# The wide rotary projection of the last layer, rebuilt with rotary partners on one row, products on VectorE and the weights loaded in groups

## Chip, cores and metric

One Trainium2 chip; the program runs on 1 core. The metric is the device time of one execution in microseconds (us), lower is better.

## What is computed

A chain of four layers (attention and feed-forward each) over 4096 tokens of 256 features. The part that matters here is the projection of the last layer: queries, keys and values from the normalised tokens, and the rotary turn of queries and keys. Cut from the reference:

```python
# 8 query heads, 4 key heads, head size D = 128, hidden 256
def _rotate_half(x):
    x1, x2 = (x[..., :x.shape[-1] // 2], x[..., x.shape[-1] // 2:])
    return jnp.concatenate((-x2, x1), axis=-1)
...
q = q * cos + _rotate_half(q) * sin
k = k * cos + _rotate_half(k) * sin
```

In the program each layer's tensors are features by tokens: feature f of a head and feature f + 64 are rotary partners.

## The kernel before

The program is a row of stages, one after the other, each a class `Stage` with buffers of its own, and a barrier of all engines at its end. Nothing of one stage runs beside another. Stage names (`n3`, `p3`, `a3`, ...) stand in front of the buffers' names; the profile leaves the digit out, so `p_Q` is the buffer `Q` of any of the four projections `p0` to `p3`. Only `p3` is changed: it lies between `n3`, which writes the normalised tokens transposed (`xnT`), and the attention `a3`.

`p3` is `project_stage` with `rope` set, 12 tiles (J = 12: 8 query heads and 4 key heads, 128 features each) and 512 value columns. It works through 8 chunks of 512 tokens (CH = 512), two to a turn of a hardware loop. Each number is held as two parts of type float32r, a high part and a rest, and a product takes the three pairs `PAIRS` of parts, times two halves of the 256 input features: 6 matmuls to a tile of 128 x 512. For each chunk:

- ScalarE casts `xT` to the high part `x0` (L443), VectorE subtracts for the rest `x1` (L500). This "split" of chunk n+1 stands ahead of chunk n's tiles on both engines.
- TensorE makes tile j in `Q[j % 2]` (L416, 6 matmuls), then turns tile j-1 by a matmul with the permutation matrix `perm` into `R` (L406, a full float32 matmul, two instructions in the trace).
- ScalarE copies `Q` to `qs` with the query scale (L475). GpSimd multiplies `qs` by the cosine into `tc` (L545). VectorE multiplies `R` by the sine into `ts` (L514) and adds `tc` and `ts` into `fin` (L518). SyncE stores `fin` (L383).
- At the end of the chunk TensorE makes the values `V` (L427, 48 matmuls of 256 columns in 4 groups), ScalarE copies each group (L484), SyncE stores them in 4 transfers (L386).

`project_stage` itself stays as it is in the changed program (`p0`, `p1` and `p2` use it). The lines that set the order in it:

```python
# SyncE, chunk n = 2i + u
if more:
    sp.wait_ge(x_ready, n + 1)
    load(i + 1, u)
for j in range(J):
    sp.wait_ge(ready, n * J + (j + 1 + credits))
    sp.dma_start(qk_out(i, u, j), part[:, j] if parts else fin[:, j % 2]).then_inc(tile_stored[j % 2], 16)
sp.wait_ge(v_copied, (n + 1) * VS + 2)
...
# VectorE, tile m
dve.wait_ge(r_ready, m + 1)
half = sin[:, u * CH:(u + 1) * CH]
link(dve.tensor_tensor(ts[:, k], RP[k][:], half, ALU.mult))
dve.wait_ge(cos_ready, m + 3)
dve.tensor_tensor(fin[:, j % FS], tc[:, k], ts[:, k], ALU.add).then_inc(f_ready, 1)
# ScalarE, tile m, ahead of its copy of Q to qs
act.wait_ge(f_ready, m + 1)
act.wait_ge(cos_ready, m + 1)
```

So the load that SyncE issues at the head of chunk n is that of chunk n+2. At the start the whole weight (128 x 2 x 2048 numbers, 2 MiB), `perm`, the two tables and two chunks of tokens are loaded; the weight is split in one cast (L487) and one subtraction (L528), and TensorE waits for both.

Of the kernel before, what the change touches and what calls it, by code (L numbers as in the profile page):

```python
# [23 lines left out]
P = 128  # L24
B, S, D = 4, 1024, 256
TOK = B * S
CH = 512
KC = D // P
TT = CH // P
# [4 lines left out]
PAIRS = [(0, 0), (0, 1), (1, 0)]  # L34
# [51 lines left out]
def one(ap, i):  # L86

    return ap[bass.ds(i, 1)]
# [212 lines left out]
def project_stage(nc, name, consts, xnT, w, q_tiles, k_tiles, v_cols, q_scale, qk_out, v_out, rope=None, parts=False):  # L301
# [6 lines left out]
    st = Stage(nc, name)  # L308
    with st.ctx:
        J = q_tiles + k_tiles  # L310
        NW = J * P + v_cols
        VB = v_cols // 256
        VS = TT * VB // 2
        VD = len(v_out(0, 0))
        xT = st.sb("xT", [P, 2, KC, CH])
        xs = [st.sb(f"x{k}", [P, 2, KC, CH], F32R) for k in range(2)]
        wf = st.sb("wf", [P, KC, NW])
        wt = [st.sb(f"w{k}", [P, KC, NW], F32R) for k in range(2)]
        FS = J if parts else 2
        QS = J if parts and not rope else 2  # L320
        qs = st.sb("qs", [P, QS, CH])
        if rope:
            perm = st.sb("perm", [P, P])
            cos = st.sb("cos", [P, S])
            sin = st.sb("sin", [P, S])
            tc = st.sb("tc", [P, 2, CH])
            ts = st.sb("ts", [P, 2, CH])
            RP = [st.ps(f"R{k}") for k in range(2)]
        if parts:
            part = st.sb("part", [P, FS, 3, CH], BF16)  # L330
            rest = st.sb("rest", [P, FS, CH])
        if rope or not parts:
            fin = st.sb("fin", [P, FS, CH])
        else:
            fin = qs
        vs = st.sb("v", [P, 2, TT, v_cols])
        QP = [st.ps(f"Q{k}") for k in range(2)]
        VP = [st.ps(f"V{k}") for k in range(2)]
        consts_in = st.sem("consts_in")
        x_in = [st.sem(f"x_in{u}") for u in range(2)]  # L340
        wh_ready = st.sem("wh_ready")
        w_ready = st.sem("w_ready")
        x_free = st.sem("x_free")
        xh_ready = st.sem("xh_ready")
        x_ready = st.sem("x_ready")
        q_ready = st.sem("q_ready")
# [3 lines left out]
        f_ready = st.sem("f_ready")  # L350
        hi_ready = st.sem("hi_ready")
# [4 lines left out]
        v_ready = st.sem("v_ready")  # L356
        v_copied = st.sem("v_copied")
        v_stored = [st.sem(f"v_stored{u}") for u in range(2)]
        dve_self = st.sem("dve_self")
        assert J % 2 == 0  # L360
        terms = [(c, a, b) for c in range(KC) for a, b in PAIRS]
        block = st.ctx.enter_context(nc.Block())
# [170 lines left out]
        @block.gpsimd  # L533
        def _(pool):
            pool.sem_inc(cos_ready, 2)
            pool.sem_inc(v_copied, 2)
            if not rope:
                return
            with pool.Fori(0, B) as i:
                for u in range(2):  # L540
                    for j in range(J):
                        m, k = (i * 2 + u) * J + j, j % 2
                        pool.wait_ge(q_copied, m + 3)
                        pool.wait_ge(f_ready, m + 1)
                        pool.tensor_tensor(tc[:, k], qs[:, k], cos[:, u * CH:(u + 1) * CH], ALU.mult).then_inc(cos_ready, 1)  # L545

# [1663 lines left out]
def build_layers(nc, a, out):  # L2212

    def scratch(name, shape, dt=F32):
        return nc.dram_tensor(name, shape, dt).ap()
# [10 lines left out]
    def head_major(ap):  # L2226

        return lambda i, u: [(t, t + 1, one(ap, i)[:, :, u * CH + t * P:u * CH + (t + 1) * P, :].rearrange("b c p n -> p b c n"))
                             for t in range(TT)]
# [5 lines left out]
    xnT = xnT_rows.rearrange("(c p) t -> p c t", p=P)  # L2235
    g = scratch("g", (TOK, D))
# [19 lines left out]
    def qk_parts(i, u, j):  # L2256
# [5 lines left out]
                  rope=(a["perm16"], a["cos16"], a["sin16"]), parts=True)  # L2262
# [19 lines left out]
    NQ, NK = 8, 4  # L2282
    q3, k3 = scratch("q3", (B * NQ, P, S)), scratch("k3", (B * NK, P, S))
    v3, o3 = scratch("v3", (B, NK, S, P)), scratch("o3", (B, NQ, S, P))
    update_stage(nc, "n3", a, tiles(x2), x_out=tiles(x3), xnT=xnT, o_in=token_major(on), w_o=a["wo2"], o_chunks=KC, g_in=tiles(g))

    def qk3(i, u, j):
        dst = one(q3, i * NQ + j) if j < NQ else one(k3, i * NK + (j - NQ))
        return dst[:, :, u * CH:(u + 1) * CH].rearrange("b p t -> (b p) t")
    project_stage(nc, "p3", a, xnT, a["w3"], NQ, NK, NK * P, float(np.float32(1.0 / np.sqrt(128.0))), qk3, head_major(v3),  # L2290
                  rope=(a["perm128"], a["cos128"], a["sin128"]))
    attention_stage(nc, "a3", a, q3.rearrange("(u h) p s -> u h p s", h=NQ // NK), k3, v3.rearrange("b k s n -> (b k) s n"),
                    o3.rearrange("b (k h) s n -> (b k) h s n", h=NQ // NK), B * NK, NQ // NK, 1, P, True)
    swiglu_stage(nc, "f3", xnT, a["wg3"], a["wu3"], a["wd3"], tiles(g))
# [5 lines left out]
def shape_constants():  # L2300

    bf = mybir.dt.np(BF16)
    eye, ones = np.eye(P, dtype=np.float32), np.ones((P, P), np.float32)
    c = {"ident": eye, "identb": eye.astype(bf), "ones": ones, "tri": np.triu(ones),
         "mask": (np.triu(ones, 1) * NEG).astype(bf), "maskT": (np.tril(ones, -1) * NEG).astype(bf),
         "iota": np.tile(np.arange(8, dtype=np.float32), (P, 1))}
    for dh in (16, 128):
        half = dh // 2
        inv = (np.float32(1.0) / np.float32(10000.0) ** (np.arange(0, dh, 2, dtype=np.float32) / np.float32(dh))).astype(np.float32)
        angle = np.arange(S, dtype=np.float32)[:, None] * inv[None, :]  # L2310
        feature = np.arange(P) % dh
        perm = np.zeros((P, P), np.float32)
        for p in range(P):
            if feature[p] < half:
                perm[p + half, p] = -1.0
            else:
                perm[p - half, p] = 1.0
        c[f"perm{dh}"] = perm
        c[f"cos{dh}"] = np.ascontiguousarray(np.cos(angle)[:, feature % half].T)
        c[f"sin{dh}"] = np.ascontiguousarray(np.sin(angle)[:, feature % half].T)  # L2320
    return c


# [34 lines left out]
```

## Time and profile before

| | us |
|---|---|
| device time, median of 3 runs | 4505.31 |
| lowest, highest run | 4503.14, 4505.93 |
| the profiled execution: span of its records | 4508.3 |
| PE, DVE, ACT, POOL busy in that span | 3632.4, 2219.4, 1696.1, 547.6 |
| stage `p3`, first load issued | at 3101.04 |
| stage `p3`, last store of values issued | at 3405.54 |

The profiled execution has no time of its own beside its span, which is 3.0 us (0.07%) above the median of the runs. PE is TensorE's matmuls, PEld its weight loads, DVE VectorE, ACT ScalarE, POOL GpSimd, SP (SPq) SyncE's queue. The ends of matmuls are modelled, so matmuls that follow each other overlap in the rows: their pace is read from the starts. A releaser (`<-`) is what an engine's idle time ended on.

### The profile page before, as it was taken

The numbers are of one execution on the slowest core, as the hardware profiler recorded it, in microseconds if no ns is written. First come the engines' busy times: TensorE is split into PE (matmuls) and PEld (weight loads), VectorE is DVE, ScalarE is ACT, GpSimd is POOL, SyncE is SP. The second block draws the span as 40 slices with busy tenths as digits, with TensorE's granted clock in tenths as the row PEclk, the third lists the DMA queues.
The fourth block names the chain that finished last, engine by engine and source line by source line (L and its number), as shares of the span: only waits on it lengthen the run. The fifth ranks groups of instructions, "written<-read, shape, count | busy, mean of one in ns | idle before, by whom it ended". The sixth has DMA issues, their size and how long they took to land. (4 is left out here: it accounts for less than half of the span.)

```text
span 4508.3 us, 67855 instructions
## 1 busy us (share of the span) xinstructions
PE 3632.4 (81%) x22248; PEld 2558.4 (57%) x22248; DVE 2219.4 (49%) x4112; ACT 1696.1 (38%) x2820; POOL 547.6 (12%) x382
## 2 busy tenths in 40 slices
PE   5798956699998545679999839936997999998978
PEld 4687844344443444544444326624666888887867
DVE  3233246677775640557777500035775666664201
ACT  3333324255555221345555502212323444443321
POOL 0011212300000000010000020021441111111210
PEclk9899977799999776779999959967998999999999
DMA  5321154734551133793455152255333222221145
GB/s 192 106 73 51 42 192 170 136 46 61 66 67 30 53 61 124 242 204 45 63 65 67 27 185 81 94 195 182 135 131 104 81 62 81 81 63 57 40 131 150
DMA packets 457627, 454.87 MB, mean 101 GB/s; under 512 B 103485, under 2 KB 377600, under 8 KB 455952
## 3 DMA queue, kind: packets, MB, share of 16 engines
q1 hardware_dynamic: 454352, 444.39, 37.4%
q0 software_dynamic: 3072, 7.83, 0.5%
q8 instruction: 121, 1.98, 0.2%
q14 instruction: 82, 0.67, 0.1%
HBM read 265.20 MB, written 187.48 MB: 100 GB/s over the span
## 5 line engine op out<-in xcount | busy, mean ns | idle before, releaser
L1197 DVE TENSOR_REDUCE a_pm<-a_SC 128x1 f32<-128x512 f32 (+3 forms) x1216 | 768.2, 660 | 260.2 <-PE a_SC L1056 148.2
L1170 ACT ACTIVATE a_pT<-a_ST 128x1024 f32<-128x1024 f32 (+3 forms) x704 | 583.5, 868 | 483.0 <-PE a_ST L1080 284.6
L1054 PE MATMUL a_SC<-a_ks,a_qs 96*128 96x512 bf16 (+3 forms) x1536 | 489.4, 349 | 87.2 <-DMA a_maskT<-in_maskT 51.3
L1080 PE MATMUL a_ST<-a_qs,a_ks 99*128 99x512 bf16 (+3 forms) x1536 | 420.4, 334 | 12.2 <-ACT a_pT L1170 7.6
L416 PE MATMUL p_Q<-p_x,p_w 128*128 128x512 f32 x1152 | 344.1, 444 | 88.9 <-DVE p_w L528 73.1
L693 PE MATMUL a_O<-a_v,a_pT 128*128 128x128 f32 (+1 forms) x2816 | 414.9, 294 | 0.0
L736 ACT ACTIVATE a_prob<-a_SC,a_nmax 128x1024 f32<-128x1024 f32 (+7 forms) x288 | 225.9, 784 | 495.3 <-DVE a_nmax L778 464.2
L1054 PEld LDWEIGHTS a_SC<-a_ks,a_qs 96*128 96x128 bf16 x1536 | 150.4, 100 | 415.4 <-DVE a_pm L1197 262.5
L693 PEld LDWEIGHTS a_O<-a_v,a_pT 128*128 128x128 f32 x2816 | 372.9, 192 | 11.6
L667 PE MATMUL a_SC<-a_kp,a_qp 128*128 128x512 f32 (+2 forms) x1344 | 348.2, 391 | 28.7 <-DVE a_kp L811 22.3
L416 PEld LDWEIGHTS p_Q<-p_x,p_w 128*128 128x128 f32 x1152 | 223.7, 197 | 187.7 <-issue 140.6
L1095 PE MATMUL a_OT<-a_pT,a_vp 128*32 128x512 f32 (+3 forms) x3072 | 327.3, 498 | 0.0
L778 DVE TENSOR_REDUCE a_nmax<-a_SC 128x1 f32<-128x1024 f32 (+7 forms) x288 | 232.3, 807 | 152.8 <-PE a_SC L670 79.7
L667 PEld LDWEIGHTS a_SC<-a_kp,a_qp 128*128 128x128 f32 x1344 | 234.2, 192 | 65.0 <-issue 32.6
L1080 PEld LDWEIGHTS a_ST<-a_qs,a_ks 99*128 99x128 bf16 x1536 | 150.8, 99 | 167.6 <-ACT a_pT L1170 49.6
L683 PE MATMUL a_T<-a_ident,a_prob 128*128 128x128 f32 x1408 | 205.0, 276 | 40.8 <-ACT a_prob L736 40.0
L545 POOL TENSOR_TENSOR p_tc<-p_qs,p_cos 128x512 f32<-128x512 f32 x128 | 170.8, 1340 | 475.0 <-ACT p_qs L475 474.4
L218 PE MATMUL n_S<-n_wo,n_oT 128*128 128x256 f32 x768 | 195.2, 418 | 25.3 <-ACT n_oT L243 25.3
L1083 PE MATMUL a_ST<-a_maskT,a_identb 128*128 128x128 bf16 x1024 | 212.2, 221 | 0.0
L1056 PE MATMUL a_SC<-a_mask,a_identb 128*128 128x128 bf16 x1024 | 211.1, 231 | 0.0
L1409 DVE TENSOR_TENSOR f_h<-f_U,f_sg 128x512 f32<-128x512 f32 x96 | 66.3, 691 | 270.1 <-ACT f_sg L1376 270.1
L218 PEld LDWEIGHTS n_S<-n_wo,n_oT 128*128 128x128 f32 x768 | 160.0, 211 | 57.2 <-ACT n_oT L243 25.7
(217 smaller groups left out, 5396.1 us busy)
## 6 DMA issues: line engine op xcount, KB each, us to landing
a_qs<-q_parts SPq DMA_DIRECT2D x192, 128.0 KB, 6.7
a_ks<-k_parts SPq DMA_DIRECT2D x192, 128.0 KB, 7.2
q<-p_fin SPq DMA_DIRECT2D x80, 256.0 KB, 2.0
xnT<-n_xnT SPq DMA_DIRECT2D x32, 512.0 KB, 2.9
p_xT<-xnT SPq DMA_DIRECT2D x32, 512.0 KB, 4.8
n_g<-g SPq DMA_DIRECT2D x32, 512.0 KB, 6.8
r_w<-in_re_w SPq DMA_DIRECT2D x16, 1024.0 KB, 8.6
a_q<-q SPq DMA_DIRECT2D x32, 512.0 KB, 4.1
```

The source lines that it names most:

```text
L218: last = pe.matmul(SP_[t // 2][:, t % 2, :], oT[:, t * o_chunks + c, :], wo[:, c, :], start=(c == 0), stop=(c == o_chunks - 1))
L416: last = pe.matmul(QP[j % 2][:], wt[a][:, c, j * P:(j + 1) * P], xs[b][:, u, c, :], start=term == terms[0], stop=term == terms[-1])
L667: last = pe.matmul(SC[k][:, lo:hi], q[:, u, h, c, qb * P:(qb + 1) * P], key[:, u, c, lo:hi], start=term == terms[0], stop=term == terms[-1 ...
L693: last = pe.matmul(O[k][:], pT[:, k, b, :], vt[:, u, b, :], start=(b == 0), stop=(b == nb[s] - 1))
L736: act.activation(prob[:, k, 0:nb[s] * P], SC[k][:, 0:nb[s] * P], ACT.Exp, bias=nmax[:, k:k + 1], accum_out=rsum[:, s % 4:s % 4 + 1]).then_ ...
L778: dve.tensor_reduce(nmax[:, k:k + 1], SC[k][:, 0:nb[s] * P], AX, ALU.max, negate=True).then_inc(m_ready, 1)
L1054: last = pe.matmul(bank, qs[0:KR, u, j, qb * P:(qb + 1) * P], ks[0:KR, u, j, lo:hi], start=True, stop=not diag)
L1080: last = pe.matmul(src[:, j - j0, lo:hi], ks[0:KR + NR, u, j, kb * P:(kb + 1) * P], qs[0:KR + NR, u, j, kb * P + lo:kb * P + hi], start=Tr ...
L1083: last = pe.matmul(src[:, j - j0, 0:P], identb[:], maskT[:], start=False, stop=True)
L1095: last = pe.matmul(OT[32 * j:32 * j + 32, lo:hi], vp[:, u % 2, kb, j, :], pT[:, kb % 2, j, lo - kb * P:hi - kb * P], start=(kb == 0), stop ...
L1170: act.activation(dst, src, ACT.Exp).then_inc(e_ready, 1)
L1197: dve.tensor_reduce(pm[:, j:j + nh, qb, lo // 512:lo // 512 + 1], src, AX, ALU.max).then_inc(sc_used, 1)
```

## The change

Only stage `p3` is replaced, by the new `rotary_project_stage`, called with `parts=0`.

- The host arranges the columns of the query and key weights anew: two heads make a pair, and a pair is two tiles, x = 0 with features 0 to 63 of both heads, x = 1 with features 64 to 127. Partners then stand on the same partition. There are J = 6 pairs to a chunk.
- TensorE makes both tiles of a pair in one PSUM buffer of two banks (`Q`, three of them; 12 matmuls). There is no permutation matmul.
- VectorE multiplies the pair, 1024 numbers per partition, by the cosine straight from PSUM (`tc`), and by the sine, whose table now has a sign for each half, with the halves swapped on writing (`ts[:, k, ::-1]`). The query scale is a factor in both. It then adds the two. ScalarE's copy `qs` and GpSimd's product are gone.
- The weights come in 4 groups of 512 columns, each with a semaphore, a cast and a subtraction of its own.
- There are no hardware loops; the 8 chunks are written out. SyncE's `body(n)` loads chunk n+1 at its head.
- A pair is stored in two transfers, one for each half.

```diff
+def rotary_project_stage(nc, name, consts, xnT, w, q_pairs, k_pairs, v_cols, q_scale, qk_out, v_out, tables, parts=0):
...
+        J = q_pairs + k_pairs
+        QK = J * 2 * P
+        NW = QK + v_cols
+        NG = (NW + 511) // 512
...
+        FS = J if parts else 2
+        QD = parts if parts else 1
+        xT = st.sb("xT", [P, 2, KC, CH])
...
+        QP = [st.ps(f"Q{k}", (P, 2, CH)) for k in range(3)]
+        VP = [st.ps(f"V{k}") for k in range(2)]
...
+        groups = [(g * 512, min(NW, g * 512 + 512)) for g in range(NG)]
+
+        def loop(eng, body):
+            for n in range(2 * B):
+                body(n)
...
+        @block.sync
+        def _(sp):
+            def load_w(g):
+                lo, hi = groups[g]
+                sp.dma_start(wf[:, :, lo:hi], w.rearrange("(c p) n -> p c n", p=P)[:, :, lo:hi]).then_inc(w_in[g], 16)
+
+            def load(n):
+                sp.dma_start(xT[:, n % 2], xnT[:, :, n * CH:(n + 1) * CH]).then_inc(x_in[n % 2], 16)
+
+            def body(n):
+                if 0 < n < 2 * B - 1:
+                    sp.wait_ge(x_ready, n)
+                    load(n + 1)
+                for j in range(J):
+                    m = n * J + j
...
+                        sp.wait_ge(f_ready, m + 1)
+                        for x in range(2):
+                            sp.dma_start(qk_out(n, j, x), fin[:, j % FS, x]).then_inc(pair_stored[j % FS], 16)
+                sp.wait_ge(v_copied, (n + 1) * VS + 2)
+                for lo, hi, dst in v_out(n // 2, n % 2):
+                    sp.dma_start(dst, vs[:, n % 2, lo:hi, :].rearrange("p t (c n) -> p t c n", n=P)).then_inc(v_stored[n % 2], 16)
+            load_w(0)
+            load(0)
+            for t, src in ((cos[:, 0], tables[0]), (sin[:], tables[1])):
+                sp.dma_start(t, src).then_inc(tables_in, 16)
+            for g in range(1, NG):
+                load_w(g)
+            load(1)
+            loop(sp, body)
...
+        @block.tensor
+        def _(pe):
+            def body(n):
+                pe.wait_ge(x_ready, n + 1)
+                for j in range(J):
+                    m = n * J + j
+                    if n == 0:
+                        pe.wait_ge(w_ready, (j * 2 * P) // 512 + 1)
+                    if m >= len(QP):
+                        pe.wait_ge(turned, m - len(QP) + 1)
...
+                    last.then_inc(q_ready, 1)
+                if n == 0:
+                    pe.wait_ge(w_ready, NG)
+                for k in range(VS):
+                    pe.wait_ge(v_copied, n * VS + k + 1)
...
+        @block.scalar
...
+            def split(n):
+                act.wait_ge(x_in[n % 2], (n // 2 + 1) * 16)
+                if n >= 2:
+                    act.wait_ge(v_ready, (n - 1) * VS)
+                act.copy(xs[0][:, n % 2], xT[:, n % 2]).then_inc(xh_ready, 1)
+
+            def body(n):
+                if n + 1 < 2 * B:
+                    split(n + 1)
...
+                for k in range(VS):
+                    act.wait_ge(v_ready, n * VS + k + 1)
+                    act.copy(vs[:, n % 2].rearrange("p t n -> p (t n)")[:, k * 512:(k + 1) * 512], VP[k % 2][:]).then_inc(v_copied, 1)
...
+        @block.vector
+        def _(dve):
+            def split(n):
+                dve.wait_ge(xh_ready, n + 1)
+                dve.tensor_tensor(xs[1][:, n % 2], xT[:, n % 2], xs[0][:, n % 2], ALU.subtract).then_inc(x_ready, 1)
+
+            def body(n):
+                half = slice(n % 2 * CH, (n % 2 + 1) * CH)
+                if n + 1 < 2 * B:
+                    split(n + 1)
+                for j in range(J):
+                    m, k = n * J + j, (n * J + j) % 2
+                    factor = q_scale if j < q_pairs else 1.0
+                    dve.wait_ge(q_ready, m + 1)
+                    if m >= 2:
+                        dve.wait_ge(f_ready, m - 1)
+                    dve.scalar_tensor_tensor(out=tc[:, k], in0=QP[m % len(QP)][:], scalar=factor,
+                                             in1=cos[:, 0:1, half].broadcast_to([P, 2, CH]), op0=ALU.mult, op1=ALU.mult)
+                    dve.scalar_tensor_tensor(out=ts[:, k, ::-1], in0=QP[m % len(QP)][:], scalar=factor,
+                                             in1=sin[:, :, half], op0=ALU.mult, op1=ALU.mult).then_inc(turned, 1)
+                    dve.wait_ge(turned, m + 1)
+                    if m >= 2:
+                        dve.wait_ge(pair_stored[j % 2], (m // 2) * 32)
+                    dve.tensor_tensor(fin[:, j % FS], tc[:, k], ts[:, k], ALU.add).then_inc(f_ready, 1)
...
+            for g, (lo, hi) in enumerate(groups):
+                dve.wait_ge(wh_ready, g + 1)
+                dve.tensor_tensor(wt[1][:, :, lo:hi], wf[:, :, lo:hi], wt[0][:, :, lo:hi], ALU.subtract).then_inc(w_ready, 1)
+                if g == 0:
+                    split(0)
+            dve.wait_ge(tables_in, 32)
+            loop(dve, body)
...
-    project_stage(nc, "p3", a, xnT, a["w3"], NQ, NK, NK * P, float(np.float32(1.0 / np.sqrt(128.0))), qk3, head_major(v3),
-                  rope=(a["perm128"], a["cos128"], a["sin128"]))
...
+    rotary_project_stage(nc, "p3", a, xnT, a["w3"], NQ // 2, NK // 2, NK * P, float(np.float32(1.0 / np.sqrt(128.0))), qk3, head_major(v3),
+                         (a["cos128"], a["sin128"]))
```

How instructions stand on VectorE, at the turn from chunk 0 to chunk 1 of `p3` (before; ISA, REGISTER_ALU are waits and counters):

```order
L518 TENSOR_TENSOR p_fin<-p_tc,p_ts 128x512
L499 ISA
L500 TENSOR_TENSOR p_x<-p_xT,p_x 128x1024
L512 ISA
L514 TENSOR_TENSOR p_ts<-p_R,p_sin 128x512
L46 REGISTER_ALU
L515 REGISTER_ALU
L517 ISA
L518 TENSOR_TENSOR p_fin<-p_tc,p_ts 128x512
```

And the same turn in the changed program (L710 is the split, L722 and L724 the two products, L729 the addition):

```order
L729 TENSOR_TENSOR p_fin<-p_tc,p_ts 128x1024
L710 TENSOR_TENSOR p_x<-p_xT,p_x 128x1024
L722 SCALAR_TENSOR_TENSOR p_tc<-p_Q,p_cos 128x1024
L724 SCALAR_TENSOR_TENSOR p_ts<-p_Q,p_sin 128x2x512
L729 TENSOR_TENSOR p_fin<-p_tc,p_ts 128x1024
```

The two instructions of 512 numbers a tile, with 12 tiles to a chunk, have become three of 1024 numbers a pair, with 6 pairs; the split keeps its place between the chunks.

SyncE's queue at the end of chunk 0 and the head of chunk 1, before (L386 stores values, L372 loads tokens, here those of chunk 3):

```order
L383 DMA k<-p_fin 128x512
L384 ISA
L386 ISA
L386 DMA v<-p_v 128x4x128
L386 ISA
L386 DMA v<-p_v 128x4x128
L386 ISA
L386 DMA v<-p_v 128x4x128
L386 ISA
L386 DMA v<-p_v 128x4x128
L379 REGISTER_ALU
L372 ISA
```

The stage's first loads and the first chunk in the changed program (L606 weights, L609 tokens, L632 tables, L625 pairs, L628 values):

```order
L606 DMA p_wf<-in_w 128x2x512
L609 DMA p_xT<-xnT 128x2x512
L632 DMA p_cos<-in_cos 128x1024
L632 DMA p_sin<-in_sin 128x2048
L606 DMA p_wf<-in_w 128x2x512 x3
L609 DMA p_xT<-xnT 128x2x512
L625 DMA q<-p_fin 2x64x512 x8
L625 DMA k<-p_fin 2x64x512 x4
L628 DMA v<-p_v 128x4x128 x4
L609 DMA p_xT<-xnT 128x2x512
```

The load behind the four stores of values is that of chunk 2 here, and it stands behind everything that chunk 0 stores.

## Rows read from the trace of the kernel before

**Rows 1.** Groups by line in the stage (3098 to 3405): busy us, mean ns | idle before.

```profile
L416 PE MATMUL p_Q<-p_x,p_w 128*128 128x512 f32 x576 | 182.7, 455 | 29.4 <-DVE p_w L528 25.6 <-PE p_V L427 3.8
L518 DVE TENSOR_TENSOR p_fin<-p_tc,p_ts 128x512 f32<-128x512 f32 x96 | 134.3, 1399 | 16.2 <-DVE p_ts L514 15.2 <-POOL p_tc L545 0.2
L545 POOL TENSOR_TENSOR p_tc<-p_qs,p_cos 128x512 f32<-128x512 f32 x96 | 126.1, 1318 | 277.5 <-ACT p_qs L475 276.9
...
L406 PE MATMUL p_R<-p_qs,p_perm 128*128 128x512 f32 x192 | 102.1, 613 | 2.0 <-ACT p_qs L475 0.7
```

**Rows 2.** The stage as one window: length, busy us (instructions) by engine, granted clock, DMA share.

```profile
3122.00:3404.00 282.00, 274.55 (x1152) 190.79 (x1152) 203.89 (x199) 81.94 (x134) 126.14 (x96) 0.99 0.36 125
```

**Rows 3.** Timeline of one tile in chunk 0: start, us, engine, line.

```profile
3139.25 1.75 DVE L518 TENSOR_TENSOR p_fin<-p_tc,p_ts 128x512 f32<-128x512 f32 x1 [0.22 <-DVE p_ts L514]
...
3140.92 0.68 DVE L514 TENSOR_TENSOR p_ts<-p_R,p_sin 128x512 f32<-128x512 f32 x1
3141.08 0.60 ACT L475 ACTIVATE p_qs<-p_Q 128x512 f32<-128x512 f32 x1 [1.97 <-DVE p_fin L518]
3141.17 0.33 SPq L383 DMA_DIRECT2D q<-p_fin  x1
...
3141.79 1.78 DVE L518 TENSOR_TENSOR p_fin<-p_tc,p_ts 128x512 f32<-128x512 f32 x1 [0.19 <-DVE p_ts L514]
```

**Rows 4.** Timeline of the stage's start.

```profile
3101.04 0.39 SPq L366 DMA_DIRECT2D p_wf<-in_w  x1
...
3103.10 12.59 SPq L372 DMA_DIRECT2D p_xT<-xnT  x3
3112.81 1.04 ACT L443 CAST p_x<-p_xT 128x1024 fp32r<-128x1024 f32 x1 [15.53 <-DMA p_xT<-xnT]
...
3122.26 5.48 PE L416 MATMUL p_Q<-p_x,p_w 128*128 128x512 f32 x12 [25.60 <-DVE p_w L528]
```

**Rows 5.** Timeline at the turn from chunk 0 to chunk 1; last row: chunk 2's start.

```profile
3159.76 3.01 PE L416 MATMUL p_Q<-p_x,p_w 128*128 128x512 f32 x12 [0.38 <-PE p_V L427]
3159.90 1.05 ACT L443 CAST p_x<-p_xT 128x1024 fp32r<-128x1024 f32 x1
3160.18 2.30 SPq L386 DMA_DIRECT2D v<-p_v  x4
3160.99 1.23 DVE L500 TENSOR_TENSOR p_x<-p_xT,p_x 128x1024 fp32r<-128x1024 f32 x1 [3.79 <-ACT p_x L443]
...
3162.74 0.65 SPq L372 DMA_DIRECT2D p_xT<-xnT  x1
...
3195.53 3.01 PE L416 MATMUL p_Q<-p_x,p_w 128*128 128x512 f32 x12 [0.76 <-PE p_V L427]
```

**Rows 6.** The token loads of the stage, issue to landing.

```profile
DMA to landing us min/median/max: 3.5/4.3/10.5
```

**Rows 7.** Timeline of the stage's end.

```profile
3403.24 2.30 SPq L386 DMA_DIRECT2D v<-p_v  x4
3409.34 0.36 SPq L617 DMA_DIRECT2D a_ident<-in_ident  x1
```

**Rows 8.** Timeline of TensorE in the narrow projection p0.

```profile
70.69 5.75 PE L416 MATMUL p_Q<-p_x,p_w 128*128 128x512 f32 x24 [0.41 <-PE p_V L427]
76.28 3.03 PE L427 MATMUL p_V<-p_w,p_x 128*128 128x256 f32 x24
```

**Rows 9.** VectorE's groups over the whole span, forms near the new ones.

```profile
L778 DVE TENSOR_REDUCE a_nmax<-a_SC 128x1 f32<-128x1024 f32 x64 | 78.4, 1225 | 98.6 <-PE a_SC L667 70.6 <-PE a_SC L670 28.1
...
L274 DVE TENSOR_TENSOR n_xnew<-n_x,n_tmp 128x1024 f32<-128x1024 f32 x32 | 39.2, 1225 | 2.6
...
L2140 DVE SCALAR_TENSOR_TENSOR r_o<-r_O,r_b 128x512 f32<-128x512 f32 x16 | 11.1, 692 | 158.6 <-PE r_O L2107 158.6
```

**Rows 10.** Windows of TensorE around idle time: length, busy, granted clock, DMA.

```profile
3122.00:3128.00 6.00, 5.74 (x13) 0.50 0.00 0
3404.00:3408.00 4.00, 0.00 (x0) 0.62 0.91 262
```

More of the change, by code:

```diff
@@ L2285, in build_layers, with qk3 @@
     update_stage(nc, "n3", a, tiles(x2), x_out=tiles(x3), xnT=xnT, o_in=token_major(on), w_o=a["wo2"], o_chunks=KC, g_in=tiles(g))
-    def qk3(i, u, j):
-        dst = one(q3, i * NQ + j) if j < NQ else one(k3, i * NK + (j - NQ))
-        return dst[:, :, u * CH:(u + 1) * CH].rearrange("b p t -> (b p) t")
-    project_stage(nc, "p3", a, xnT, a["w3"], NQ, NK, NK * P, float(np.float32(1.0 / np.sqrt(128.0))), qk3, head_major(v3),
-                  rope=(a["perm128"], a["cos128"], a["sin128"]))
+    def qk3(n, j, x):
+        i, u = divmod(n, 2)
+        dst = q3[i * NQ + 2 * j:i * NQ + 2 * j + 2] if j < NQ // 2 else k3[i * NK + 2 * j - NQ:i * NK + 2 * j - NQ + 2]
+        return dst[:, x * (P // 2):(x + 1) * (P // 2), u * CH:(u + 1) * CH]
+    rotary_project_stage(nc, "p3", a, xnT, a["w3"], NQ // 2, NK // 2, NK * P, float(np.float32(1.0 / np.sqrt(128.0))), qk3, head_major(v3),
+                         (a["cos128"], a["sin128"]))
     attention_stage(nc, "a3", a, q3.rearrange("(u h) p s -> u h p s", h=NQ // NK), k3, v3.rearrange("b k s n -> (b k) s n"),
@@ L2320, in shape_constants @@
         c[f"sin{dh}"] = np.ascontiguousarray(np.sin(angle)[:, feature % half].T)
+    c["sin128"] = np.stack([c["sin128"], -c["sin128"]], axis=1)
+    del c["perm128"]
     return c
@@ L2328, with by_halves @@
     t = {name: np.asarray(v) for name, v in inputs.items()}
+    def by_halves(w, dh, per_tile):
+        return w.reshape(D, -1, per_tile, 2, dh // 2).transpose(0, 1, 3, 2, 4).reshape(D, -1)
     def repeated(v, shape):
@@ L2345 @@
         "re_w2": t["L2_ffn_W2"], "re_b2": repeated(t["L2_ffn_b2"][:, None, :], (8, P, D)),
-        "w3": np.concatenate([t[f"L3_attn_W{c}"] for c in "qkv"], axis=1), "wo3": t["L3_attn_Wo"],
+        "w3": np.concatenate([by_halves(t["L3_attn_Wq"], P, 2), by_halves(t["L3_attn_Wk"], P, 2), t["L3_attn_Wv"]], axis=1), "wo3": t["L3_attn_Wo"],
         "wg3": t["L3_ffn_w_gate"].T, "wu3": t["L3_ffn_w_up"].T, "wd3": t["L3_ffn_w_down"].T,
```

85 lines of the change are left out of this document (added).

## The prediction

> **What bounds it now.** Only stage p3 changes and a barrier ends each stage, so the question is what p3 takes: from its first load at 3101.04 us to its last store of values, issued at 3405.54. I read the groups by line first [rows 1]: the rotation matmuls alone are 102.1 us of TensorE, and VectorE's addition takes 1399 ns on average for 512 numbers. Seen as one window [rows 2], TensorE is busy 274.55 of 282.00 us at a granted clock of 0.99, VectorE 203.89, GpSimd 126.14. That looks like TensorE's stage, but matmul rows overlap; the timeline of one tile [rows 3] shows who sets the pace. From one addition's start to the next is 2.54 us (3139.25 to 3141.79), in which VectorE has 1.75 for the addition, 0.68 for the sine product of the same size and 0.19 of wait between them: it never rests. ScalarE's copy waits for the addition, GpSimd and the rotation wait for the copy. Tiles at the chunk's edges, where VectorE's addition is short, go at TensorE's own pace instead. So two engines are close to the bound in turn, and a gain needs both relieved.
>
> Three more places. The start [rows 4]: loads go out at 3101.04, tokens are there at 3112.81, TensorE starts at 3122.26, behind one cast and one subtraction of the whole weight. The turn of a chunk [rows 5]: chunks start at 3159.76 and 3195.53, 35.8 us apart, and the split of the next chunk's tokens finds them long loaded, since the load goes out two chunks ahead. A load takes 3.5 to 10.5 us, 4.3 in the median, to land [rows 6]. The end [rows 7]: four stores of values are issued in 2.30 us, and the next stage's first load comes 3.8 after the last.
>
> **The change, part by part.** *TensorE.* The rotation goes. A pair is 12 matmuls. In the narrow projection 24 of them take 5.59 us from start to start (76.28 - 70.69), and 24 value matmuls some 3.0 [rows 8]: 2.8 us a pair, 6 x 2.8 + 6.0 = 22.8 us a chunk.
>
> *VectorE.* Per pair two products out of PSUM and an addition, 1024 numbers each. No row has a scalar_tensor_tensor of 1024. From below: a reduction of 1024 out of PSUM takes 1225 ns, an addition of 1024 in SBUF 1225 too [rows 9]. From above: the scalar_tensor_tensor of 512 out of PSUM takes 692 [rows 9], twice that is 1.38. I take 1.225, because length sets these rows, not the operation (692 against 0.68 us for the plain sine product of 512 [rows 3]); the reversed write of the halves I cost at nothing, up to the same 1.38. With the 0.19 of wait that stands ahead of an addition today [rows 3], rounded to 0.2, a pair costs 3 x 1.225 + 0.2 = 3.88 us, a chunk 23.3. Each chunk but the last also carries a split, 1.23 [rows 5]. That is 24.5 against TensorE's 22.8: **VectorE is the bound**. GpSimd has nothing left in the stage, so what stretched the addition from 0.69 to 1.75 is gone.
>
> *ScalarE* loses 12 copies of 0.60 a chunk. They cost nothing today beyond the chain above; its split and the 4 value copies remain. *Stores* are as many bytes in as many transfers (12 of 256 KB). A buffer is wanted again two pairs, 7.8 us, after its addition; two issues and a landing take about 3, so that wait is free.
>
> *The token load.* This is what takes the gain away. SyncE loads chunk n+1 at the head of its body n, behind every store of chunk n-1, and VectorE subtracts exactly these tokens at the head of its own body n, ahead of chunk n's pairs. The second listing of SyncE's order shows it: pairs, 4 stores of values, then the load. So at each turn VectorE, done with its last pair, waits through: 0.17 us until SyncE sees the addition (141.00 to 141.17 [rows 3]); two stores issued at 0.52 each (four loads between 3101.04 and 3103.10 [rows 4]), 1.03; four stores of values until the load, 3162.74 - 3160.18 = 2.56 [rows 5]; the landing, 4.3; the cast, 1.05, and 0.04 to the subtraction [rows 5]. Together **9.15 us**. The landing's ends are 3.5 and 10.5 [rows 6]; the latter is the stage's second load with 3.5 MiB queued ahead, while the median comes behind just these four stores of values, so I stay with 4.3. It happens for chunks 2 to 7, six times: chunks 0 and 1 are loaded at the start.
>
> Are the values copied by then? Let S be the start of a chunk's pairs on VectorE. Its third pair is read at S + 10.2 (2 x 3.88 + 2.45); only then may TensorE begin the sixth, done at S + 13.0, values at S + 19.0, VectorE's last addition at S + 23.3. Yes, with 4 us to spare.
>
> *The start.* The second chunk's tokens land today at about 3103.6 + 10.5 = 3114.1. There will be 0.44 MiB more (the sine table doubles, perm goes); 0.5 MiB more took 1.3 us (3112.8 to 3114.1), so 3115.2. Cast, gap, subtraction: VectorE's first pair starts at 3117.5. The four groups of the weight are split before, one by one as they land, so 8 us of casting and subtracting no longer stand ahead of TensorE, which by then has pairs ready.
>
> *The end.* After the last addition: 0.17 + 1.03, then four stores of values in 2.30, 3.5 together.
>
> **Sum**: 3117.5 + 48 x 3.875 (186.0) + 6 x 1.23 (7.4) + 6 x 9.15 (54.9) + 3.5 = 3369.3, against 3405.5: 36.2 us less. The profiled span becomes 4472.1. It stands 3.0 above the median of the runs; the median goes from 4505.3 to **4469.1**.
>
> **The clock.** After the stage TensorE stops, and within 4 us its granted clock is 0.62 on average, so on its way to the low level of 1.2 GHz; at the stage's start it stays at 0.50 through 6 us with 5.74 busy [rows 10]. In the new stage TensorE fills three pairs ahead by S + 27.4 and then rests until S + 36.1 (the next S is 33.7 later): 8.7 idle us a chunk, where now it has under 1. So every chunk's pairs 3 and 4 will run at the low level, 13 matmuls in 5.74 us [rows 10], 5.2 a pair. That is hidden: the fourth pair is ready at S + 2.45 + 5.2 = 7.7 and wanted at S + 11.6. I cost it at nothing; it would cost from the point where the values are late.
> The Trainium skill (TensorE: Matmul & The Clock Gate, section "HAM oscillation — how this bites in real kernels") says that when TensorE waits too long between tiles the clock is throttled again and every tile starts cold. By that rule, the rows agree on the fall, and the sum holds only as long as the cold stretch ends before the values.
>
> **Rivals.**
> - *Slower: the clock stays low through the whole chunk.* For it: 8.7 idle us each turn, and then a TensorE with gaps between pairs (2.8 busy of 3.88). Against: the stage now leaves the low level after about 6 busy us [rows 2, 10]. At the low level a chunk is 6 x 5.2 + 48 x 0.24 = 42.7 us, and TensorE, starting at about 3108.5, ends at 3450, the stage at 3453: 48 us more, 4553. It turns the sign once a chunk of TensorE exceeds 33.7 + 36.2 / 6 = 39.7 us. Chance 0.07. A half measure, low through pairs 4 to 6 and part of the values, costs up to 5.7 us a chunk: 4485 to 4503, chance 0.10.
> - *The load is hidden after all,* SyncE's queue being short and the landing early: without the 9.15, 4469 - 55 = 4414. Against: SyncE's order and the semaphores leave no way round. Chance for half of that or more, 0.05.
> - *VectorE's products are dearer.* At 1.38 each, 96 x 0.16 = 15 us: 4484, still my case. At 1.60 the gain is gone. Nothing in the rows of VectorE's forms speaks for it: 0.04.
> - *The change doesn't do what it says:* the pairs go no faster since the stores or the buffers hold VectorE: near 4505, 0.04.
>
> **Numbers.** The forecast itself, 0.70, reaches from 4461 (landing 3.5, a start 3 us earlier) to 4490 (products at 1.38, landings a microsecond later). With the nearer parts of the other cases the range is 4445 to 4500. A change under 0.2% (9 us) can't be told from none here. Faster by more: 0.86; within: 0.06; slower: 0.08.
>
> **What would show it.** Right: pairs 3.9 us apart on VectorE, each product near 1225 ns; VectorE idle about 9 us six times ahead of the split, its releaser ScalarE's cast, whose own is the load of tokens; six TensorE gaps of 8 to 9 us, with a lower granted clock; the stage some 268 us from first load to last store issued, other stages as before. Wrong: idle time of VectorE on TensorE's pairs; products over 1.4 us; the load landing before VectorE is done; a TensorE clock below 0.8 over the stage.

## The result, and the profile after

The changed kernel is slower: 4797.78 us in the median of 4 runs (4794.02 to 4802.32), against 4504.23 of the kernel before (4 runs, 4500.75 to 4505.93). The ratio is 1.066, with an interval of 1.064 to 1.067: 293.6 us more, where 36 less were forecast.

All of it lies in stage `p3`. The profiled span of the changed kernel is 4794.1 us. Its groups by line in the stage, with busy us, mean ns and the idle time before them:

```profile
L656 PE MATMUL p_Q<-p_x,p_w 128*128 128x512 f32 x576 | 193.3, 505 | 313.7 <-DVE p_ts L724 300.9 <-DVE p_x L710 12.8
...
L729 DVE TENSOR_TENSOR p_fin<-p_tc,p_ts 128x1024 f32<-128x1024 f32 x48 | 58.8, 1225 | 238.2 <-DMA q<-p_fin 224.2 <-DMA k<-p_fin 13.5
L722 DVE SCALAR_TENSOR_TENSOR p_tc<-p_Q,p_cos 128x1024 f32<-128x1024 f32 x48 | 58.4, 1217 | 0.0
L724 DVE SCALAR_TENSOR_TENSOR p_ts<-p_Q,p_sin 128x1024 f32<-128x1024 f32 x48 | 58.3, 1214 | 0.0
...
L710 DVE TENSOR_TENSOR p_x<-p_xT,p_x 128x1024 fp32r<-128x1024 f32 x8 | 9.8, 1225 | 147.7 <-ACT p_x L681 147.5
L681 ACT CAST p_x<-p_xT 128x1024 fp32r<-128x1024 f32 x8 | 8.4, 1045 | 318.2 <-DMA p_xT<-xnT 318.2
```

Read the busy columns first: nothing that VectorE does is dear, each of the three is at 1.21 to 1.23 us. The idle column holds the loss. The addition (L729) waits 237.7 us for stores of its buffer, the split (L710) another 147.5. TensorE waits 300.9 us for VectorE, where its groups in [rows 1] wait for nothing but the weight at the start and some 6 us more. The timeline of chunk 0 and of the turn to chunk 1 (start, us, engine, line):

```profile
3096.05 0.39 SPq L606 DMA_DIRECT2D p_wf<-in_w  x1
...
3114.52 1.22 DVE L722 SCALAR_TENSOR_TENSOR p_tc<-p_Q,p_cos 128x1024 f32<-128x1024 f32 x1
...
3118.16 30.59 SPq L625 DMA_DIRECT2D q<-p_fin  x8
...
3131.42 1.22 DVE L729 TENSOR_TENSOR p_fin<-p_tc,p_ts 128x1024 f32<-128x1024 f32 x1 [7.50 <-DMA q<-p_fin]
...
3141.67 1.23 DVE L729 TENSOR_TENSOR p_fin<-p_tc,p_ts 128x1024 f32<-128x1024 f32 x1 [6.76 <-DMA q<-p_fin]
...
3151.92 1.23 DVE L729 TENSOR_TENSOR p_fin<-p_tc,p_ts 128x1024 f32<-128x1024 f32 x1 [6.76 <-DMA q<-p_fin]
...
3162.17 1.22 DVE L729 TENSOR_TENSOR p_fin<-p_tc,p_ts 128x1024 f32<-128x1024 f32 x1 [6.76 <-DMA q<-p_fin]
3169.30 11.47 SPq L628 DMA_DIRECT2D v<-p_v  x4
3180.80 1.82 SPq L609 DMA_DIRECT2D p_xT<-xnT  x1
3186.92 1.04 ACT L681 CAST p_x<-p_xT 128x1024 fp32r<-128x1024 f32 x1 [53.49 <-DMA p_xT<-xnT]
3187.99 1.22 DVE L710 TENSOR_TENSOR p_x<-p_xT,p_x 128x1024 fp32r<-128x1024 f32 x1 [24.59 <-ACT p_x L681]
3189.14 1.22 DVE L722 SCALAR_TENSOR_TENSOR p_tc<-p_Q,p_cos 128x1024 f32<-128x1024 f32 x1
```

From the third pair on, additions stand 10.25 us apart (3131.42, 3141.67, 3151.92, 3162.17) where VectorE has 3.5 us of work. A pair stores two transfers of 256 KB, so one takes 5.12 us: 51 GB/s. The chunk takes 3189.14 - 3114.52 = 74.6 us, against 35.8 between chunk starts before [rows 5]. A window inside the chunk (length, busy us by engine, granted clock, DMA share, GB/s) shows what the DMA engines do in it:

```profile
3122.00:3152.00 30.00, 18.74 (x91) 14.97 (x89) 8.98 (x9) 2.35 (x4) 0.00 (x0) 0.83 0.13 52
```

They are busy for 0.13 of their time, two sixteenths, and move 52 GB/s, while a queue of transfers waits for them. Before, the whole stage ran at a share of 0.36 and 125 GB/s [rows 2].

The end, where the last stores of values and the next stage's first load stand:

```profile
3673.94 1.23 DVE L729 TENSOR_TENSOR p_fin<-p_tc,p_ts 128x1024 f32<-128x1024 f32 x1 [6.75 <-DMA q<-p_fin]
3680.92 10.99 SPq L628 DMA_DIRECT2D v<-p_v  x4
3698.43 0.35 SPq L817 DMA_DIRECT2D a_ident<-in_ident  x1
```

From first load to last store issued the stage takes 3691.91 - 3096.05 = 595.9 us, against 304.5 before [rows 4, 7], and 2.7 more until the next stage loads (6.5 against 3.8 [rows 7]). That is 291.4 + 2.7 = 294.1, the whole difference of the medians. (The two profiled spans differ by 285.8 only: the unchanged stages ahead of `p3` were 5.0 us shorter in this execution and those behind it 3.3, as the profiled run was above its median before and below it here.) The stage's parts add up: 18.5 to the first product, 48 pairs of 3.52 (169.0), six splits of 1.14 (6.8), 237.7 and 147.5 of waits, and 16.7 after the last addition ended: 596.2.

**What differs in the stores** can be read in the listings of the change. Before, a store was `128x512`: one tile, partition by partition. Now it is `2x64x512`: `qk_out` gives two heads, and the transfer has the two heads as its outermost dimension and 64 features within. Bytes and the length of a row (512 numbers, 2 KB) are the same.

### The profile page after: what moved, and what is told of

The parts are those of the page before. It is cut to its first block and busy times, and to the rows that moved or that the text cites. A ratio compares the mean times of both kernels' runs of the same rounds, so it can differ in the third digit from the quotient of the medians.

```text
span 4794.1 us, 66098 instructions
## 1 busy us (share of the span) xinstructions
PE 3587.5 (75%) x22056; PEld 2550.4 (53%) x22056; DVE 2192.9 (46%) x4067; ACT 1640.2 (34%) x2727; POOL 421.0 (9%) x286
## 5 line engine op out<-in xcount | busy, mean ns | idle before, releaser
L656 PE MATMUL p_Q<-p_x,p_w 128*128 128x512 f32 x576 | 193.3, 505 | 313.7 <-DVE p_ts L724 300.9
L656 PEld LDWEIGHTS p_Q<-p_x,p_w 128*128 128x128 f32 x576 | 142.5, 254 | 362.6 <-DVE p_ts L724 298.8
L1025 POOL TENSOR_TENSOR a_qp<-a_q,a_qp 128x1024 fp32r<-128x1024 f32 (+1 forms) x33 | 84.9, 2572 | 1518.7 <-ACT a_qp L930 1518.7
L416 PE MATMUL p_Q<-p_x,p_w 128*128 128x512 f32 x576 | 160.6, 432 | 60.2 <-DVE p_w L528 48.2
```

What stands on the lines that cost most here:

```text
L656: last = pe.matmul(QP[m % len(QP)][:, x], wt[a][:, c, at:at + P], xs[b][:, n % 2, c, :], start=term == terms[0], stop=term == terms[-1])
```

## The experiments

Theory A: the stores are slow since their outermost dimension has 2 entries, and so only two DMA engines work on one. Theory B: what is slow is writing rows of two heads, which lie far apart in memory, or halves of a head. Theory C: the issuing is slow, since a store has three dimensions or since one queue issues them all. The expectations call these three A, B and C as well. Two more are tested beside them. Theory D: something else of the new stage, the number of its transfers, its two buffers or its late load. Theory E: the rest of the change would be slow too.

**1. The same stage with the heads interleaved on the partitions.** Feature f of both heads stands on partitions 2f and 2f + 1, so that the 64 features can come first in the store. Weight columns are put in that order (with `SPREAD = 64`), and so are the rows of the two tables.

```diff
-        return dst[:, x * (P // 2):(x + 1) * (P // 2), u * CH:(u + 1) * CH]
+        return dst[:, x * (P // 2):(x + 1) * (P // 2), u * CH:(u + 1) * CH].rearrange("h f t -> f h t")
...
-        return w.reshape(D, -1, per_tile, 2, dh // 2).transpose(0, 1, 3, 2, 4).reshape(D, -1)
+        return w.reshape(D, -1, per_tile, 2, SPREAD, dh // 2 // SPREAD).transpose(0, 1, 3, 4, 2, 5).reshape(D, -1)
```

> The changed kernel, but the two heads of a pair are interleaved on the partitions, so that a store is 64 x 2 x 512 instead of 2 x 64 x 512: same bytes, same 2 KB rows at the same addresses, same number of stores. Theory A (a store runs on as many DMA engines as its outermost dimension has entries, here 2, so 256 KB take 5.1 us): the stores take 2 us again, pairs come every 3.9 us, and the time is what was forecast, 4469 (4455 to 4490). Theory B (what is slow is writing rows of two heads 512 KB apart, or two halves of a head): the rows are the same, so 4798 stays. Theory C (SyncE's issuing is slow since a pair's two stores have three dimensions): 4798 stays too, with issues of 1.2 us.

Measured: 4455.48 us (4 runs, 4450.9 to 4460.92) beside 4501.13, ratio 0.990 (0.988 to 0.992). The timeline of chunk 0 and of the turn:

```profile
3097.69 0.39 SPq L606 DMA_DIRECT2D p_wf<-in_w  x1
...
3116.05 1.22 DVE L722 SCALAR_TENSOR_TENSOR p_tc<-p_Q,p_cos 128x1024 f32<-128x1024 f32 x1
3117.18 1.21 DVE L724 SCALAR_TENSOR_TENSOR p_ts<-p_Q,p_sin 128x1024 f32<-128x1024 f32 x1
3118.43 1.23 DVE L729 TENSOR_TENSOR p_fin<-p_tc,p_ts 128x1024 f32<-128x1024 f32 x1
...
3119.57 1.22 DVE L722 SCALAR_TENSOR_TENSOR p_tc<-p_Q,p_cos 128x1024 f32<-128x1024 f32 x1
...
3136.05 1.23 DVE L729 TENSOR_TENSOR p_fin<-p_tc,p_ts 128x1024 f32<-128x1024 f32 x1
3138.84 2.40 SPq L628 DMA_DIRECT2D v<-p_v  x4
3141.29 1.02 SPq L609 DMA_DIRECT2D p_xT<-xnT  x1
3146.47 1.04 ACT L681 CAST p_x<-p_xT 128x1024 fp32r<-128x1024 f32 x1 [11.53 <-DMA p_xT<-xnT]
3147.55 1.22 DVE L710 TENSOR_TENSOR p_x<-p_xT,p_x 128x1024 fp32r<-128x1024 f32 x1 [10.27 <-ACT p_x L681]
3148.69 1.22 DVE L722 SCALAR_TENSOR_TENSOR p_tc<-p_Q,p_cos 128x1024 f32<-128x1024 f32 x1
...
3151.09 9.23 PE L656 MATMUL p_Q<-p_x,p_w 128*128 128x512 f32 x30 [8.59 <-DVE p_ts L724]
```

No addition waits for a store, pairs are 3.52 us apart, the store lands 2.5 us after its issue in the median, and a chunk takes 32.6. The work of every engine, the order of the queues and the buffers are those of the changed kernel. What is left of it is the wait that the prediction named, once a chunk. So A stands. B falls, since the rows and their addresses are the same, and so does the part of C on three dimensions, since a store still has them. E falls, and D cannot be the cause of the 294 us, since this kernel has the same number of transfers, the same buffers and the late load.

**2. One store for each head**, a plain 64x512, four to a pair, the rest as changed.

```diff
-                            sp.dma_start(qk_out(n, j, x), fin[:, j % FS, x]).then_inc(pair_stored[j % FS], 16)
+                            for h in range(2):
+                                sp.dma_start(qk_out(n, j, x)[h], fin[h * 64:(h + 1) * 64, j % FS, x]).then_inc(pair_stored[j % FS], 16)
...
-                        dve.wait_ge(pair_stored[j % 2], (m // 2) * 32)
+                        dve.wait_ge(pair_stored[j % 2], (m // 2) * 64)
```

> The changed kernel, but each store is split in two, one for each head, of 64 x 512 (128 KB). Theory A: 64 rows outermost, all engines, so about 4475: the forecast plus two more issues of 0.5 us in each of 6 turns. Theory B, if what costs is one transfer over two heads: the same, so this run speaks only beside rows_outermost. Theory C: faster issues, as many bytes.

Measured: 4460.95 (one run). A store lands 2.4 us after its issue in the median. Neither weights nor tables were touched, and there are twice as many transfers: it is the shape, and not the number of transfers. The time is 14 us under the 4475 that was expected, since that was worked out from the forecast of 4469, which experiment 1 undercut by as much. Beside experiment 1 the two more issues at each turn show as expected: VectorE's waits at the six turns are 66.5 us, there 59.1.

**3. The kernel before with the new shape.** A store there is a tile of 128 rows. Here it has the form 2 x 64 x 512: the even features of the head take the first 64 rows of the tile, the odd ones the rest. (In their own order the two dimensions would be one run of 128 rows.) So queries and keys lie in memory with their features in another order, the same for both, and the products over the features, which is all that uses them, stay what they were. Bytes and row lengths don't change.

```diff
-        return dst[:, :, u * CH:(u + 1) * CH].rearrange("b p t -> (b p) t")
+        return dst[:, :, u * CH:(u + 1) * CH].rearrange("b (f h) t -> (b h) f t", h=2)
```

> The kernel before, unchanged but for the stores of queries and keys of the last layer: each 128 x 512 store is written as 2 x 64 x 512 (feature rows of even and odd number, the same permutation for queries and keys). Theory A: 96 stores of 5.1 us, 492 us where the stage took 304 with a pace of 2.6 us a tile: the stage becomes 540 to 590 us, the kernel 4740 to 4790. Theory B or C: rows of one head only, no second head, so at most 20 us more.

Measured: 4744.71 (one run) beside 4501.13, so 243.6 more. 96 stores at 5.12 in place of 96 tiles at 2.54 [rows 3] would be 248. A window of its stage shows the same share and rate as in the changed kernel:

```profile
3140.00:3170.00 30.00, 19.84 (x65) 12.71 (x66) 7.34 (x12) 4.35 (x8) 7.60 (x6) 0.83 0.13 52
```

With the pairs, the products on VectorE and the groups of the weight all absent, the shape alone brings the loss. Here a store holds rows of one head only, so this too speaks against theory B.

**4. Four, eight and sixteen rows outermost** in the kernel before: the line of experiment 3 with `h=4`, `h=8` and `h=16`, in one kernel each.

> The kernel before with its query and key stores of the last layer written as 4 x 32 x 512. Theory A: four engines, 2.56 us a store and 102 GB/s; the stage makes a tile every 2.6 us and then 4 stores of values, so the stores just fit: 4505 to 4545. If instead any outermost dimension but the 128 rows has a fixed cost, 4745 as with 2 x 64 x 512.

> The kernel before, query and key stores of the last layer as 8 x 16 x 512. Theory A: eight engines, 1.28 us a store and no queue. With 4 engines (4586) VectorE's additions waited 188 us for stores, since with two buffers the landing of a store, not only its share of the engines, stands in a tile's turn. With 8 a store lands within 3 to 4 us and is wanted after 5: 4505 to 4525. A fixed cost of a third dimension would leave it at 4586.

> The same as 16 x 8 x 512. Theory A: all sixteen engines, a store lands in 2.0 us as one of 128 rows does: 4505 within 6 us. A cost of the permuted rows or of the third dimension itself would show here alone.

Measured, with the result of experiment 3 in the first row (each one run; the third column is VectorE's wait for stores in the whole stage; the last is the median of 7, 9, 1 and 1 runs):

| outermost | us | waits for stores, us | kernel before beside it, us |
|---|---|---|---|
| 2 | 4744.71 | 376.6 | 4501.13 |
| 4 | 4586.58 | 187.7 | 4505.00 |
| 8 | 4502.63 | 81.9 | 4506.98 |
| 16 | 4500.87 | 2.5 | 4506.98 |

The time falls with the number of rows outermost, and at 8 and 16 it is that of the kernel before. The expectation for four was missed: it was to be near no loss and lost 81.6 us. A window inside its chunk 0, one at that chunk's end, then the first stretch with eight:

```profile
3124.00:3138.00 14.00, 10.92 (x37) 6.41 (x36) 5.27 (x8) 2.39 (x4) 5.24 (x5) 1.00 0.24 69
3146.00:3158.00 12.00, 9.02 (x48) 6.34 (x47) 5.17 (x8) 2.85 (x5) 3.81 (x3) 1.00 0.25 76
```

```profile
3124.00:3138.00 14.00, 13.87 (x48) 8.57 (x47) 8.35 (x12) 3.00 (x5) 7.25 (x6) 1.00 0.41 98
```

At four the DMA share is a quarter, as four engines of sixteen that never rest would give. But they move 69 to 80 GB/s where the stage only stores, not twice the 52 of two. 256 KB at 76 GB/s are 3.45 us, 0.91 more than a tile of 2.54, and 96 x 0.91 = 87 is near the loss of 82. This is the step that the expectation had wrong: it took four engines at 102 GB/s. With eight the share of 0.41 is under the half that eight engines can give: they rest at times. VectorE still waits 81.9 us for stores in that stage, yet the addition's mean falls from 1399 [rows 1] to 938 ns, 44 us over 96 of them, and VectorE's other waits in the stage fall by 26 (for the rotation from 34.9 to 27.2, for the split's cast from 41.6 to 36.1, for its own product from 15.2 to 2.3); the whole kernel takes no longer. With sixteen a store lands 2.8 us after its issue in the median, not in the 2.0 of the kernel before, which the expectation had, and its issue takes 0.55 us, not 0.33; nothing has to wait for that. Why four engines move less than twice what two do was not tried.

**5. The second queue.** The changed kernel, with the stores of the second half issued by ScalarE.

```diff
-                        for x in range(2):
-                            sp.dma_start(qk_out(n, j, x), fin[:, j % FS, x]).then_inc(pair_stored[j % FS], 16)
+                        sp.dma_start(qk_out(n, j, 0), fin[:, j % FS, 0]).then_inc(pair_stored[j % FS], 16)
...
+                for j in range(J):
+                    act.wait_ge(f_ready, n * J + j + 1)
+                    act.dma_start(qk_out(n, j, 1), fin[:, j % FS, 1]).then_inc(pair_stored[j % FS], 16)
```

> The changed kernel, but the second store of each pair is issued by ScalarE instead of SyncE. Theory A: both queues' stores run on the same 2 engines, so 4798 within 15 us. Theory C (the issuing queue is the limit): the two run side by side, the wait of VectorE's addition halves, 240 us of it become about 120 and the kernel about 4600 or less.

Measured: 4802.29 (one run), the same as with one queue. Additions are again 10.25 us apart:

```profile
3144.15 1.23 DVE L731 TENSOR_TENSOR p_fin<-p_tc,p_ts 128x1024 f32<-128x1024 f32 x1 [6.76 <-DMA q<-p_fin]
3154.40 1.22 DVE L731 TENSOR_TENSOR p_fin<-p_tc,p_ts 128x1024 f32<-128x1024 f32 x1 [6.75 <-DMA q<-p_fin]
```

Their waits for stores are 237.7 us (234.7 for those of queries, 3.0 for those of keys), as in the changed kernel. Two queues share what one had, so the limit lies behind the queues, and the rest of theory C falls.

**6. Six buffers.** The changed kernel with a buffer for each pair of a chunk, so that an addition waits for stores of the chunk before.

```diff
-        FS = J if parts else 2
+        FS = J
...
-                    if m >= 2:
-                        dve.wait_ge(pair_stored[j % 2], (m // 2) * 32)
+                    if n:
+                        dve.wait_ge(pair_stored[j], n * 32)
```

> The changed kernel with six buffers for the result of the addition instead of two, so that all six pairs of a chunk can be stored before one is wanted again. Theory A in the form of a throughput limit (two engines move 51 GB/s): the queue of stores takes 6 x 10.25 = 61.5 us a chunk all the same, and only what VectorE waits at the turn can shrink: 4740 to 4790. Rival (a latency that more buffers would hide, as a store of 5 us with 3.9 us a pair would be): 4550 or less.

Measured: 4793.33 (one run). VectorE's waits in the stage:

```profile
DVE p_x L710 <- ACT p_x L681: 313.1, 6, 52.5
...
DVE p_fin L729 <- DMA k<-p_fin: 13.9, 2, 7.1
DVE p_fin L729 <- DMA q<-p_fin: 13.5, 2, 6.8
```

The time is 3 us above the 4740 to 4790 that were expected, within the scatter of such runs: next to nothing was won. The wait has moved, not gone. VectorE now runs through its six pairs without a stop in every chunk but the last, where the four waits for stores above stand, and waits 52 us at each turn, because the token load is issued behind twelve stores. SyncE's own row shows the queue pushing back: the issue of a store, 511 ns at the least, takes about 5 us.

```profile
L625 SPq DMA_DIRECT2D q<-p_fin x64: 511/4792/7207, 3116.1 to 3653.0; - x64
L625 SPq DMA_DIRECT2D k<-p_fin x32: 3422/5004/7211, 3146.7 to 3673.8; - x32
```

With the number of transfers (experiment 2), the buffers (this one) and the late load (experiment 7) each tried, nothing of theory D is left as the cause.

**7. The load two chunks ahead**, as in the kernel before, on the changed kernel and on that of experiment 1.

```diff
-                if 0 < n < 2 * B - 1:
-                    sp.wait_ge(x_ready, n)
-                    load(n + 1)
+                if n + 2 < 2 * B:
+                    sp.wait_ge(x_ready, n + 1)
+                    load(n + 2)
```

> The changed kernel with the early load alone, its stores still 2 x 64 x 512. Its chunks are 74.6 us apart, of which 6 pairs at 10.25 are 61.5. Theory A (two engines carry the stores): the floor is 96 x 5.12 = 492 us for a stage that took 596, so 50 to 80 us are won at most, 4720 to 4750, and the additions still wait for stores. Rival (the late load is the main loss): back to 4500.

> rows_outermost with one more edit: SyncE loads chunk n+2 at the head of chunk n, as the kernel before does, instead of chunk n+1. In rows_outermost VectorE idles 59.1 us ahead of the split in 6 turns (10.3 at the first), and chunks are 32.6 us apart. Theory (the load behind all stores is what these turns cost): the idle time goes, a chunk takes what VectorE or TensorE needs, 22.3 to 22.8 us, so 6 x 9.8 = 59 us less: 4397 (4390 to 4415). Rival (the stores of values or the copies hold the turn as well): a wait of several us stays and less than 40 us is won.

Measured on the changed kernel: 4737.06 (one run, beside 4505.00 of the kernel before), 61 less than 4797.78 and still far above. The 147.5 us at the turns are gone, but VectorE's waits for stores rise from 237.7 to 333.0: most of what the turn gave back the stores take, since 12 x 5.12 = 61.4 us a chunk are theirs alone.

Measured on experiment 1: 4401.19 (5 runs, 4396.61 to 4408.33), ratio to before 0.977 (0.976 to 0.979). **This version beats both kernels**, by 103.8 us against the one before. A window of its stage:

```profile
3110.00:3300.00 190.00, 182.51 (x960) 155.30 (x960) 180.56 (x156) 28.81 (x43) 0.00 (x0) 0.98 0.58 201
```

TensorE and VectorE are both busy for over 180 of 190 us, the clock stays at 0.98, and chunks follow each other in 22 to 24 us. So the 54 us between the two versions (4455.48 to 4401.19, on two chips; by the ratios 0.990 and 0.977, 57) are the turn's wait, as the prediction priced it at 54.9. By the traces the stage is 57.4 us shorter: the 59.1 us of waits at the turns are gone, and 2.4 of waits for stores have come in.

**8. The weight whole.** Experiment 1 with one load, cast and subtraction of the weight.

```diff
-        groups = [(g * 512, min(NW, g * 512 + 512)) for g in range(NG)]
+        groups = [(0, NW)]
```

> rows_outermost with the weight loaded, cast and subtracted whole, as before the change: what are the groups worth? VectorE's first pair can't start before the second chunk's tokens, the last load, are split, 18.4 us into the stage, whatever the weight does. The first pair on TensorE then comes after a cast of 3.6 and a subtraction of 4.4 and at the low clock: 2 to 8 us more than rows_outermost (4457 to 4463). Rival (the groups are worth all the 8 us of splitting and more): 10 to 20 us more.

Measured: 4463.61 (4 runs), ratio to before 0.991 (0.990 to 0.993). Against the 0.990 of experiment 1 that is some 7 us, inside the 2 to 8 that were expected, but the two intervals overlap. The traces show a smaller step: VectorE's first product comes 21.8 us after the first load (3095.99 to 3117.79) and waits 3.63 us for TensorE's pair, where it came 18.4 after it. So the groups give 3.4 us by the trace; whether they give more can't be told from these runs.

## Why the prediction was wrong

The sign was wrong, and the cause is one step.

**The step that failed** is the one on the stores: "Stores are as many bytes in as many transfers (12 of 256 KB) ... two issues and a landing take about 3, so that wait is free." It priced a transfer by its bytes and by a landing of the shape before. The shape was in the listing ahead of the prediction, `2x64x512`, and was not read. Measured, such a transfer takes 5.12 us of a rate that all these stores share (a second queue adds nothing to it), so two of them, 10.25, are the pace of a pair, in place of 3.9. Experiments 1, 2 and 3 show this from three sides: take the shape out, and the loss is gone (4455, 4461); put it into the kernel before, and the loss is there (4745).

The Trainium skill (DMA: Bandwidth & Descriptors, sections "Why a DMA increments its semaphore by 16 and not by 1" and "Rules for kernel authors") says that a DMA is spread over the largest number of engines, 16 at most, that divides the outermost dimension of both its sides, and that an outermost dimension under 16 confines it to at most as many engines. The traces agree: a share of 0.13 at two and 0.24 at four, which are 2 and 4 sixteenths. The rule speaks against this change outright, and should have been a rival in the prediction.

**The rival that came nearest** was "the change doesn't do what it says: the stores or the buffers hold VectorE". It had the mechanism, but its price was wrong: it ended near 4505, as if the stores could hold VectorE at the old pace but not below it. A rival on a resource needs the resource's own price in its new form; 12 x 10.25 / 2 = 61.5 us a chunk would have been the number against 35.8.

**The turn** was described rightly and then made dearer by the stores. In the changed kernel the split waits 24.6 us, not 9.15, since SyncE's queue is behind: the last two stores of the chunk are still in front of the stores of values (3163.40, when the last addition ends, to 3169.30), and four issues of values take 11.47 us, not 2.30 [rows 5].

**The rest of the sum** can be tested on experiment 1, which has all of the change but the store's shape. From first load to last store issued it takes 258.3 us (3097.69 to 3356.02), where the prediction had 268.3 (the measured terms add up to 257.3, 1.0 short by rounding):

| term | predicted | measured |
|---|---|---|
| first product after the first load | 16.5 | 18.4 |
| 48 pairs | 186.0 (3.875 each) | 169.0 (3.52 each) |
| six waits for the token load | 54.9 (9.15) | 59.1 (9.85) |
| six splits | 7.4 | 6.8 |
| after the last addition | 3.5 | 4.0 |

- The **pairs** were mis-sized. A product costs 1.22 us in its own record, as taken from [rows 9]; but the starts are 1.13, 1.25 and 1.14 us apart, because records of instructions with no wait between them overlap by 0.1 us, and the wait between product and addition is 0.04, not 0.19. So a row's mean duration is more than such an instruction adds to this chain, and the 17 us are that difference 48 times over. [rows 3] show the overlap already: 1.75, 0.68 and 0.19 are 2.62 us, in a pace of 2.54.
- The **load's wait** was described rightly, step for step, and 0.7 us short on average: from the last addition's end to the first store of values SyncE takes 1.56 us (3137.28 to 3138.84) rather than 1.20, and the landing 4.7 rather than 4.3 in the median.
- The **start** missed 1.9 us: the first product comes right behind the split of the second chunk's tokens, as said, and those landed later.
- The **clock** did what was said: the first gap of TensorE is 8.6 us, against 8.7. In experiment 1 the granted clock in and behind the first gap is:

```profile
3142.00:3151.00 9.00, 0.50 (x3) 0.07 (x1) 3.45 (x3) 1.04 (x1) 0.00 (x0) 0.69 0.37 111
3151.00:3155.00 4.00, 3.91 (x9) 3.14 (x10) 3.93 (x5) 0.00 (x0) 0.00 (x0) 0.50 0.35 131
3155.00:3160.00 5.00, 5.00 (x22) 4.02 (x22) 4.97 (x5) 0.00 (x0) 0.00 (x0) 0.94 0.28 105
```

It is 0.50, the low level of 1.2 GHz, in the stretch behind the gap, with TensorE busy 3.91 of 4.00 us, and 0.94 in the next, so mostly at the high level of 2.4 GHz; and VectorE hardly waits for a pair because of it (0.2 us in the stage). The rival on a clock that stays low is thus excluded for this kernel, and the one on dearer products by their 1.22 us. (The price of the rival on the clock has a slip that changes nothing: 13 matmuls in 5.74 us are 5.3 us for a pair, not 5.2.) In the changed kernel the mean over the whole core fell from 0.90 to 0.87, but there TensorE waits for VectorE 300 us long and VectorE never for TensorE, so the clock costs nothing.

## What to carry to other kernels

Read the outermost dimension of every DMA that a change rewrites, in the listing of the instructions, before its bytes: two heads in front of 64 features made a store of 256 KB cost 5.12 us where the features in front made it land in 2.5, and the cure was an order of columns on the host. When a stage gets faster on its engines, price the transfers at the new pace as a resource of its own, and look at the DMA share of a window: a queue that waits at a share of two sixteenths is a shape, not a load. A load should be issued ahead of the stores that it doesn't depend on; here that was worth another 54 us.

## What the runs showed of the hardware

- **The rate follows the outermost dimension** of these stores of 256 KB. At 2, 51 to 52 GB/s at a DMA share of 0.13; at 4, 69 to 80 at 0.24, so less than twice. At 8 and 16 the kernel no longer depends on it. Their issue on SyncE takes 0.52, 0.54, 0.61 and 0.55 us in the median at 2, 4, 8 and 16, where the plain tile of 128 rows takes 0.33.
- **A second issuing queue adds nothing** for such transfers: additions 10.25 us apart with one queue and with two.
- **The issue of a transfer blocks when those ahead are slow**: 511 ns at the least, about 5 us in the median with six buffers. The issuing engine then can't reach a load behind it.
- **VectorE's chain without waits** runs at 3.52 us for three instructions of 1.21 to 1.23 us, which are 3.66 in their own records. A reversed write of the two halves costs nothing that shows (1214 ns against 1217 for the plain one).
